# First attention and router in one walk: norms per tile, three weight buffers, part of the low halves on POOL

### What is the reference?

```python
def _L0_xattn_ref(query, key, value, w_q, w_k, w_v, mask):
    q = jnp.einsum('bsd,dh->bsh', query, w_q)
    k = jnp.einsum('bsd,dh->bsh', key, w_k)
    v = jnp.einsum('bsd,dh->bsh', value, w_v)
    scores = jnp.einsum('bqh,bkh->bqk', q, k) * scale
    scores = jnp.where(causal, scores, -jnp.inf)
    return jnp.einsum('bqk,bkh->bqh', jax.nn.softmax(scores, axis=-1), v)

def _L0_ffn_ref(x, w12, w3, gate_w):
    scores = jnp.einsum('btd,ed->bte', x, gate_w)
    topk_scores, topk_idx = jax.lax.top_k(scores, TOP_K)
    topk_probs = jax.nn.softmax(topk_scores, axis=-1)
    ...

x = x + _L0_xattn_ref(_layernorm(x, axis=-1), ctx_1024, ctx_1024, w_q, w_k, w_v, 1)
x = x + _L0_ffn_ref(_layernorm(x, axis=-1), w12, w3, gate_w)
x = x + _L1_xattn_ref(ctx_1024, _layernorm(x, axis=-1), ctx_1024, Wk, Wq, Wv)
x = x + _L1_ffn_ref(_layernorm(x, axis=-1), clip_x, clip_down, w_gate, w_up, w_down)
```

### Which lines change?

Each engine now walks over both stages at once. The statistics of a tile are taken in the walk, five steps ahead, with an aggregation on DVE and the root on POOL, which also does the first norm. The weights have three buffers in place of two (one of them in the tile that later stages the last block's weights). Of each 1536-wide low half DVE computes 1024 columns and POOL, in two passes, the other 512. Router tiles are placed beside the last four attention steps, the other ones after them; the router's low half of the rows goes to POOL. The context loads are issued by SP, in line with the weights and the quarters of x. Filler products of PE between the stages and in the router are left out. The later hunks, not shown, join or rename semaphores of later stages.

```diff
+    AHEAD, NEXT = 5, 6
+    LOW = 1024
...
+        norm_mv = take([T + NEXT, 2, 2])
+        norm_ve, norm_rs = take([T + NEXT, 2]), take([T + NEXT, 2])
...
-        raw = take([2, HALF])
...
+        raw = [stage[:, 0:HALF], region_x[:, T * D - HALF:T * D], region_x[:, T * D - 2 * HALF:T * D - HALF]]
...
+        BESIDE = {T - 4: (-3,), T - 3: (-2, -1), T - 2: (0, 1, 2), T - 1: (3, 4, 5)}
+
+        def at_once(step, stages):
+
+            for ahead, stage_of in stages:
+                t = step + ahead
+                if 0 <= t < T:
+                    stage_of(Tile(t, t % 2, t // 2))
+
+        def attention_and_router(a_stages, b_stages):
+
+            for s in range(-AHEAD, T):
+                at_once(s, a_stages)
+                for u in BESIDE.get(s, ()):
+                    at_once(u, b_stages)
+            for u in range(BESIDE[T - 1][-1] + 1, T):
+                at_once(u, b_stages)
...
-            for dst, src in ((wqT, wq0T), (wkT, wk0T), (wv, wv0)):
+            for dst, src in ((wqT, wq0T), (wkT, wk0T)):
...
-            for n in range(4):
+
+            def load_x(n):
                 some = slice(n * T // 4, (n + 1) * T // 4)
...
-            def load_weights(k):
-                at_least(sp, w_lo, k.t - 1)
-                sp.dma_start(raw[:, k.p, :], experts[k.t, :, :]).then_inc(w_in[k.p], 16)
-
-            steps(sp, T, [(2, load_weights)])
-
+            def load_context(t):
+                at_least(sp, a_s, t - 1)
+                sp.dma_start(ctT[:, t % 2, :, :],
+                             ctxT[t, :, :].rearrange("(c p) s -> p c s", p=P)).then_inc(ctx_loaded[t % 2], 16)
+
+            def load_weights(t):
+                at_least(sp, w_lo, t - 2)
+                at_least(sp, w_lo_rest, t - 2)
+                sp.dma_start(raw[t % 3], experts[t, :, :]).then_inc(w_in[t % 3], 16)
+
+            load_x(0)
+            load_context(0)
+            load_context(1)
+            for n in range(3):
+                load_x(n + 1)
+                load_weights(n)
+            for t in range(T):
+                if t + 2 < T:
+                    load_context(t + 2)
+                if t + 3 < T:
+                    load_weights(t + 3)
...
+            sp.wait_ge(w_lo_rest, T)
...
-            def load_context(k):
-                at_least(pool, a_s, k.t - 1)
-                pool.dma_start(ctT[:, k.p, :, :],
-                             ctxT[k.t, :, :].rearrange("(c p) s -> p c s", p=P)).then_inc(ctx_loaded[k.p], 16)
-
-            steps(pool, T, [(2, load_context)])
-
-
+            def norm_root(s):
+                row = s + AHEAD
+                some = slice(0 if row < T else 1, 2 if row >= NEXT else 1)
+                if row < T:
+                    pool.wait_ge(a_mv, row + 1)
+                if row >= NEXT:
+                    pool.wait_ge(a_mv2, row - NEXT + 1)
+                nc.gpsimd.tensor_scalar(norm_ve[:, row, some], norm_mv[:, row, some, 1], EPS, None,
+                                        ALU.add).then_inc(norm_v, 1)
+                pool.wait_ge(norm_v, row + 1)
+                nc.gpsimd.tensor_tensor(norm_rs[:, row, some], norm_ve[:, row, some],
+                                        minus_half[:, :].to_broadcast([P, some.stop - some.start]),
+                                        ALU.pow).then_inc(norm_r, 1)
+
+            def weights_rest(k):
+                rest = raw[k.t % 3][:, LOW:HALF]
+                pool.wait_ge(w_hi, k.t + 1)
+                nc.gpsimd.tensor_scalar(rest, rest, WS, None, ALU.mult).then_inc(pool_step, 1)
+                pool.wait_ge(pool_step, 10 + k.t + 1)
+                nc.gpsimd.tensor_tensor(w_low[:, k.t, LOW:HALF], rest, w_high[:, k.t, LOW:HALF],
+                                        ALU.subtract).then_inc(w_lo_rest, 1)
+
+            def a_norm(k):
+                at_least(pool, a_tr, k.t - 1)
+                pool.wait_ge(norm_r, k.t + 1)
+                nc.gpsimd.tensor_scalar(xn[:, k.p, :], xs[:, k.t, :], norm_mv[:, k.t, 0, 0:1],
+                                        norm_rs[:, k.t, 0:1], ALU.subtract, ALU.mult).then_inc(a_xn, 1)
+
+            def b_low(k):
+                pool.wait_ge(b_hi, k.t + 1)
+                nc.gpsimd.tensor_tensor(rows[:, k.t, D:2 * D], xn[:, k.p, :], rows[:, k.t, 0:D],
+                                        ALU.subtract).then_inc(b_lo, 1)
+
+            for s in range(-AHEAD, T):
+                at_once(s, [(4, a_norm)])
+                norm_root(s)
+                at_once(s, [(2, weights_rest)])
+                if s == T - 1:
+                    norm_root(T)
+                for u in BESIDE.get(s, ()):
+                    at_once(u, [(2, b_low)])
+            for u in range(BESIDE[T - 1][-1] + 1, T):
+                at_once(u, [(2, b_low)])
...
-            pe.wait_ge(const_ready, 1)
-
-            pe.wait_ge(w_loaded, 48)
-            pe.wait_ge(fold_loaded, 32)
+            pe.wait_ge(w_loaded, 32)
             for m in range(DC):
                 for c in range(DC):
-                    mm(bank(0)[:, m * D:(m + 1) * D], wqT[:, c, m * P:(m + 1) * P], wkT[:, c, :],
+                    mm(bank(5)[:, m * D:(m + 1) * D], wqT[:, c, m * P:(m + 1) * P], wkT[:, c, :],
                        start=(c == 0), stop=(c == DC - 1))
+            pe.wait_ge(fold_loaded, 32)
             mm(bank(1)[:, 0:P], wq1_s[:, :], wk1_s[:, :], start=True, stop=True).then_inc(folded, 1)
-            pe.wait_ge(folded_c, 1)
-            pe.wait_ge(bd_loaded, 16 * 4)
+            pe.wait_ge(const_ready, 1)
 
...
+                if k.t == 0:
+                    pe.wait_ge(folded_c, 1)
+                    pe.wait_ge(bd_loaded, 16 * 5)
...
-                at_least(pe, a_fin, k.t)
+                at_least(pe, a_f2, k.t)
...
-            steps(pe, T, [(0, attend), (2, projections), (1, prob_transpose), (3, transposes), (2, scores)])
-
-
-            pe.wait_ge(a_fin, T)
-            pe.wait_ge(w_hi, T)
-            expert_row = w_high[:, 0, 0:BLK]
-            idle_products(10, bank(7), expert_row)
...
-                    last = nc.tensor.transpose(bank(k.p)[:, c * P:(c + 1) * P],
...
-                idle_products(1, bank(7), expert_row)
...
-            steps(pe, T, [(1, b_transposes), (0, router)])
+            attention_and_router([(0, attend), (2, projections), (1, prob_transpose), (3, transposes), (2, scores)],
+                                 [(0, router), (2, b_transposes)])
+            expert_row = w_high[:, 0, 0:BLK]
...
+            for dst, src in ((wv, wv0.rearrange("(c p) h -> p c h", p=P)), (bdv[:, :], wv1_blocks),
...
-            act.copy(m0, bank(0).rearrange("p (c d) -> p c d", d=D)).then_inc(folded_c, 1)
+            act.copy(m0, bank(5).rearrange("p (c d) -> p c d", d=D)).then_inc(folded_c, 1)
...
-            roots(0)
...
             def weights_high(k):
-                act.wait_ge(w_in[k.p], (k.half + 1) * 16)
-                act.mul(w_high[:, k.t, :], raw[:, k.p, :], WS).then_inc(w_hi, 1)
-
-            steps(act, T, [(1, exps), (2, qk_copy), (2, v_copy), (1, pt_copy), (3, transposed),
-                           (2, weights_high)])
-
-            roots(1)
-
-            nc.scalar.preload_act_table(ACT.Exp)
+                act.wait_ge(w_in[k.t % 3], (k.t // 3 + 1) * 16)
+                act.mul(w_high[:, k.t, :], raw[k.t % 3], WS).then_inc(w_hi, 1)
 
             def b_high(k):
                 act.wait_ge(b_xn, k.t + 1)
+                act.wait_ge(w_lo, min(T, T - 2 + k.t // 4))
+                act.wait_ge(w_lo_rest, min(T, T - 2 + k.t // 4))
                 act.copy(rows[:, k.t, 0:D], xn[:, k.p, :]).then_inc(b_hi, 1)
+
+            def b_turned(k):
                 act.wait_ge(b_tr, k.t + 1)
                 at_least(act, b_r, k.t - 1)
-                act.copy(xT[:, k.p, 0:D], bank(k.p)[:, 0:D]).then_inc(b_f, 1)
-
-            steps(act, T, [(0, b_high)])
+                act.copy(xT[:, k.p, 0:D], bank(2 * k.p)[:, 0:D]).then_inc(b_f, 1)
+
+            attention_and_router([(1, exps), (2, qk_copy), (2, v_copy), (1, pt_copy), (3, transposed),
+                                  (2, weights_high)], [(1, b_turned), (2, b_high)])
...
-            for t in range(T):
-                if t % (T // 4) == 0:
-                    dve.wait_ge(x_loaded[t // (T // 4)], 16)
-                nc.vector.bn_stats(stat[:, t, :], xs[:, t, :]).then_inc(st0, 1)
-
-            dve.wait_ge(const_ready, 1)
-            dve.wait_ge(folded, 1)
-            stt(bdqs[:, :], bank(1)[:, 0:P], SCALE1, blocks[:, :], ALU.mult, ALU.mult)
-            nc.vector.tensor_reduce(parity[:, :],
-                                    blocks[:, :].rearrange("p (g a e) -> p a g e", a=2, e=DH)[:, :, :, 0],
-                                    axis=AX.X, op=ALU.max)
-            rstds(0, st0, T)
-
-
-            def a_norm(k):
-                at_least(dve, a_tr, k.t - 1)
-                normalise(xn[:, k.p, :], k).then_inc(a_xn, 1)
+            def a_early_stats(k):
+                if k.t % (T // 4) == 0:
```

(126 more changed lines are left out.)

### What did one profiled run look like?

How to read it: one execution, slowest core, us unless ns; L and a number is a source line. 1 busy time by engine, 2 the same in 40 slices (tenths; PEclk the granted TensorE clock), 3 DMA queues, 4 the chain that set the end, 5 groups by cost and what they waited for, 6 DMA issues and landing times.

```text
span 552.6 us, 14203 instructions
## 1 busy us (share of the span) xinstructions
PE 440.9 (80%) x5019; PEld 353.2 (64%) x5019; DVE 451.7 (82%) x997; ACT 308.1 (56%) x743; POOL 236.1 (43%) x333
## 2 busy tenths in 40 slices
PE   2487876861699999999999965988998883778684
PEld 2477775551289999999998953677777762332242
DVE  2488888678859988999889835699999987989894
ACT  2377777540034455435544551799999996365560
POOL 6011110003737555555555367488888851000044
PEclk9699999785899999999999986699999997799997
DMA  8256553140012213121231149500000000000013
GB/s 245 104 207 203 200 199 123 58 148 1 19 31 68 66 58 119 58 66 58 64 112 56 49 129 157 97 18 14 19 19 19 20 1 1 2 0 0 1 48 105
DMA packets 25505, 40.92 MB, mean 74 GB/s; under 512 B 3488, under 2 KB 20160, under 8 KB 25472
## 3 DMA queue, kind: packets, MB, share of 16 engines
q1 hardware_dynamic: 17024, 24.97, 13.8%
q0 software_dynamic: 7680, 15.47, 10.7%
q10 hardware_dynamic: 768, 0.09, 0.1%
HBM read 31.22 MB, written 9.31 MB: 73 GB/s over the span
## 4 chain that ended last, share of the span: by engine, by line
PE 38%; DVE 24%; ACT 16%; issue 12%; DMA 4%; POOL 2%; DVEq 2%; SPq 1%; ACTq 0%; POOLq 0%
PE ps L723 17%; PE ps L734 7%; ACT region_w L1057 5%; ACT region_w L1066 3%; DVE nm L1452 2%; ACT region_w L967 2%; DMA xs<-in_x 2%; DVE region_w L1556 2%; PE ps L630 2%; PE ps L635 2%; DVE region_w L1459 1%; DVE region_w L1578 1%; PE ps L604 1%; PE ps L712 1%; PE ps L805 1%
## 5 line engine op out<-in xcount | busy, mean ns | idle before, releaser
L723 PE MATMUL ps<-region_r,region_x 128*128 128x128 f16 x1872 | 112.0, 220 | 3.7 <-DVE region_x L1366 2.1
L723 PEld LDWEIGHTS ps<-region_r,region_x 128*128 128x128 f16 x1872 | 108.5, 98 | 5.8 <-issue 3.0
L1057 ACT ACTIVATE region_w<-ps,nm 128x128 f32<-128x128 f32 x256 | 77.0, 434 | 6.9 <-DVE nm L1452 6.9
L487 POOL DMA_INDIRECT planes<-region_r,dest_i x39 | 50.6, 1297 | 67.9 <-DVE region_r L1359 67.9
L995 ACT ACTIVATE region_r<-ps 128x512 f32<-128x512 f32 x39 | 23.3, 597 | 75.5 <-PE ps L723 75.5
L734 PE MATMUL ps<-region_r 128*128 128x256 f16 x468 | 57.5, 273 | 1.9 <-DVE region_r L1354 1.9
L1459 DVE TENSOR_TENSOR region_w<-ps,region_w 128x512 f16<-128x512 f32 x64 | 43.9, 685 | 6.8 <-ACT region_w L1066 4.6
L480 POOL DMA_INDIRECT xg_in<-rows_kept,source_i x39 | 40.2, 1032 | 20.2 <-issue 10.7
L734 PEld LDWEIGHTS ps<-region_r 128*128 128x128 f16 x468 | 44.1, 98 | 6.5 <-DVE region_r L1372 2.1
L1452 DVE TENSOR_REDUCE nm<-ps 128x4 f32<-128x512 f32 x64 | 43.4, 680 | 5.4 <-PE ps L805 5.4
L1066 ACT CAST region_w<-ps 128x512 f16<-128x512 f32 x64 | 42.5, 664 | 3.5 <-PE ps L815 3.4
(11 more groups left out here) (250 smaller groups left out, 1006.9 us busy)
## 6 DMA issues: line engine op xcount, KB each, us to landing
region_x<-in_experts SPq DMA_DIRECT2D x16, 768.0 KB, 4.4
xs<-in_x SPq DMA_DIRECT2D x4, 512.0 KB, 9.2
region_r<-in_ctxT POOLq DMA_DIRECT2D x16, 128.0 KB, 3.4
rows_kept<-region_x SPq DMA_DIRECT2D x16, 128.0 KB, 1.7
region_w<-in_ctxT SPq DMA_DIRECT2D x16, 128.0 KB, 2.1
out_x<-region_r SPq DMA_DIRECT2D x16, 128.0 KB, 1.7
xs<-planes POOLq DMA_DIRECT2D x2, 768.0 KB, 10.2
region_x<-planes SPq DMA_DIRECT2D x4, 256.0 KB, 3.5
```

Source lines behind the costliest of these rows:

```text
L487: pool.indirect_dma_start(out=planes[:, :], in_=y_out[:, n % 2, :], in_offset=None, out_offset=bass.IndirectOffsetOnAxis(ap=dest_i[:, n:n ...
L723: last = mm(bank(1 + 2 * k.p + n // HC)[:, n % HC * P:(n % HC + 1) * P], w[:, c, n * P:(n + 1) * P], xgT[:, k.p, (a + c) * P:(a + c + 1) * P],
L1057: last = act.activation(pr1[:, s % 2, j * P:(j + 1) * P], bank(4 + s)[:, j * P:(j + 1) * P], ACT.Exp, bias=nm1[:, s, j:j + 1])
```

### What were the times without the change?

| what | before |
|---|---|
| time, median of 3 runs | 553.58 us |
| lowest and highest | 549.74 and 557.68 us |
| profiled execution's own time | 554.48 us |
| its span | 552.6 us |
| busy in the span: PE, PEld | 440.9 us, 353.2 us |
| busy in the span: DVE, ACT, POOL | 451.7 us, 308.1 us, 236.1 us |
| mean granted clock of TensorE | 0.918 of full speed |
| DMA traffic | 40.92 MB, mean 74 GB/s |

### What was predicted before the run?

Bounds up to the router's last score at 119.9 us: late first projection, VectorE-led attention tiles, fillers and router. Savings of 8, 4.4, 6 less 2 back, and 1 were summed to 17 us: 537 us, range 528 to 546.

### What happened to the run time?

The kernel now needs 1.9% more time.

| what | before | after |
|---|---|---|
| time, median of 4 runs | 554.67 us | 564.73 us |
| lowest and highest | 549.74 and 557.68 us | 562.91 and 566.34 us |
| profiled execution's span | 552.6 us | 563.2 us |
| busy in the span: DVE, ACT, POOL | 451.7, 308.1, 236.1 us | 433.7, 302.4, 324.6 us |

The ratio of the times is 1.0189, with a 95% interval from 1.0106 to 1.0272: the change makes the kernel slower, by 1 to 3%; whether by more than 2% is open. The chain of waits of the changed kernel over its opening, in the columns of the earlier trace rows (start, duration, what ran), has the first quarter of x, the first projection and the router's last scores, which answer to those rows. Between them stand two repeats of the attention walk. The line of the ten filler products has no counterpart. L509 is line 509 of the kernel, and "issue" is time for which the chain names no wait.

The account below looks back on a forecast made before the run.

Parts of the forecast that it names:

- POOL's new work for a tile: Attention walk: norm 0.85 us, root 0.8 to 1.0 with addition, two passes up to 1.7 each; 4 to 5 us.
- level with the walk: POOL's new tile of 4 to 5 us set against attention tiles of about 4.8 us each; named as the risk.
- The strongest way to slower: POOL passes at 4.3 ns a column: about 6.5 us a tile, walk some 28 us longer, time about 564 us.
- The chance given to slower: Whole kernel: 0.08 slower, against 0.70 faster by over 2% and 0.22 within 2%.
- The first projection: Opening: with norms per tile the first quarter of x suffices; first projection near 13 us, 8 us less.
- The rest of the span behind the router: Later stages: untouched and waiting for the router, so all of the 17 us saved lies on the path.
- Filler products left out: Between attention and router: the ten filler products covering the second set of norm statistics go, 4.4 us less.
- six router tiles moved beside the last attention tiles: End of the walk: six of sixteen router tiles move beside the last attention tiles, 6 us less.
- crowding: Beside the last attention tiles: 2 us of the 6 us from moved router tiles expected back.
- where 1 was counted: Attention walk: VectorE sheds a third of the low half and one norm, takes on small statistics work; 1 us less in all.
- context transfers: Experiments' rival, attention walk: transfers queued behind the expert weights set the period; PE waited 1 to 2 us; no chance given.
- half clock: Experiments' rival: the loss is PE's half clock after 105 us, once the filler products are gone; no chance given.

### Why was the prediction wrong?

The prediction was 537 us, and the time is 564.7. Two of its terms held, one came out far smaller, and the one that it left out of its sum decided the outcome.

**The main cause.** POOL got more work per tile than the walk's period holds, and became the engine that sets it. With POOL's third of the expert weights' low halves given back to VectorE, and nothing else undone, the kernel took 539.5 us against 564.7 us: this third alone costs 25 us, and the rest of the change is worth a ratio of 0.972. With only the norm taken off POOL it took 551.7 us. The period of the walk was 5.77 us, 4.88 us with the norm taken off POOL, and 4.05 us with the third of the low halves taken off it; in the last case VectorE, busy 37.64 of 40 us, is the fullest engine.

**The step that failed.** The prediction put POOL's new work for a tile (a norm of 256 columns, a root, two passes over 512 columns) at 4 to 5 us, called that "level with the walk", and put nothing for it in the sum; the repeats of the walk grew by 15.9 us instead (67.6 to 83.5 us from the first tile's projection to the last one's). Two errors lie in that step. The yardstick was wrong: 4.8 us a tile was the mean from the first projection to the end, start-up and drain included, while the steady repeat of the kernel before was 4.54 us, so 5 us was over it already. And the tile was priced too low. These are POOL's instructions in one tile of the changed kernel (timeline: start, duration, instruction):

```profile
60.57 1.23 POOL L509 TENSOR_SCALAR region_r<-xs,region_r 128x256 f32<-128x256 f32 x1
61.88 0.23 POOL L491 TENSOR_SCALAR region_r<-region_r 128x2 f32<-128x2 f32 x1
62.19 0.72 POOL L494 TENSOR_TENSOR region_r<-region_r,minus_half 128x2 f32<-128x2 f32 x1
62.99 1.50 POOL L501 TENSOR_SCALAR region_x<-region_x 128x512 f32<-128x512 f32 x1
64.58 1.78 POOL L503 TENSOR_TENSOR region_w<-region_x,region_w 128x512 f16<-128x512 f32 x1
66.35 1.22 POOL L509 TENSOR_SCALAR region_r<-xs,region_r 128x256 f32<-128x256 f32 x1
```

The durations sum to 5.46 us, the gaps between them to 0.32. The norm took 1.23 us where 0.85 were put, from an addition over as many columns. The root with its addition (0.95) was in its range; of the two passes one was inside its bound of 1.7 (1.50) and one just over it (1.78), 3.28 together where 3.4 was the bound. Adding the prediction's own upper prices, 0.85 + 1.0 + 3.4, gives 5.25 us: the sum wasn't carried through.

**Part of the second pass is waiting for VectorE.** It took 1.78 us in the walk beside VectorE's low half, and 1.15 us late in the same kernel, when VectorE stood still:

```profile
64.12 1.23 DVE L1287 SCALAR_TENSOR_TENSOR region_w<-region_x,region_w 128x1024 f16<-128x1024 f32 x1 [0.64 <-ACT region_w L1031]
...
108.42 1.15 POOL L503 TENSOR_TENSOR region_w<-stage,region_w 128x512 f16<-128x512 f32 x1
```

Without that 0.63 us POOL would need about 5.14 us, still 0.60 more than 4.54. As an estimate from these rows, POOL's own work over 4.54 us and its waiting for VectorE each cost about 9 us over fifteen steady repeats: the own work alone would have used up the gain and left about 555 us, the time before, and the waiting makes the kernel slower than that. No run takes the waiting away alone.

**The strongest way to slower** was named with nearly the right time: POOL too slow, the walk 28 us longer, 564 us. Its mechanism was right, its rate wrong, and the time is luck: a tile priced too high and a loss at the walk's end that was not foreseen made up for each other. It took 4.3 ns a column for the passes and 6.5 us a tile (its own prices, 0.85 + 1.0 + 4.4, add up to 6.25); POOL needed 5.77. The stretch from the first projection to the end of the last attention product grew by 24.8 us all the same, 76.4 to 101.2, but only 15.9 of them lie in the repeats. The other 8.9 lie behind the last tile's projection (8.8 to 17.7 us). Router norms on VectorE are late there: VectorE stood idle for 4.36 us before 110.30, where by the code its norm waits for POOL's low half of a router row, which comes behind POOL's last passes, and two norms took 1.25 and 1.24 us beside a POOL pass. With the third of the low halves taken off POOL this stretch is 13.4 us, so about 4.3 of the 8.9 go with that third; what the other 4.6 are, no run separates. The chance given to slower, 0.08, was far too small for a price that was a guess from other shapes.

**What held.** The first projection came 7.2 us earlier (8 forecast): the first quarter of x was enough. The rest of the span behind the router stayed (432.7 and 432.3 us).

**What came out far smaller.** Filler products left out and six router tiles moved beside the last attention tiles were to save 10.4 us, less 2 for crowding. Behind the last attention product 6.6 us did go (22.1 to 15.5), but in the changed kernel more than that, 8.9 us, came back in front of it. From the last tile's projection to the end of the last router score the kernel before took 30.9 us and the changed one 33.2; with POOL relieved of the third it was 29.0, 1.9 less where 8.4 were forecast. From 120 us on the router tiles of the changed kernel follow each other every 1.17 us, with PE alone on the chain and a granted clock of 0.50:

```profile
127.03 0.65 PE ps L745 x4
127.68 0.52 PE ps L737 x2
128.20 0.65 PE ps L745 x4
```

In the kernel before a router tile took 1.03 us in the mean.

**A match that is luck.** With POOL relieved of the third the kernel came to 539.5 us, inside the range of 528 to 546 given for the full change. It is another kernel, with all of the low half on VectorE, and its gain is made up otherwise than forecast: its repeats took 5.8 us less where 1 was counted (67.6 to 61.9), and its end 1.9 less where 8.4 were.

**What wasn't the cause.** PE waited 15.1 us for context transfers, the largest named wait in its walk; with the contexts on another engine's queue these waits were gone and the time was 565.8 us. PE ran at half clock in the router (0.50) in the changed kernel and also in the one of 539.5 us, so the half clock does not tell the two apart. Filler products put back at the walk's end brought 568.8 us; the clock was full only until 112 us there, and 0.50 behind it, so the router at full clock is not tested.

### What carries over to other kernels?

Before work goes to an engine that looks idle, add up that engine's whole program for one repeat of the loop, with the gaps, and set it against the steady repeat read between two equal points of the chain of waits, not against a stage's mean. A price for an instruction that the trace doesn't have in that form is a range, and if its upper end exceeds the repeat, the excess times the number of repeats belongs in the sum. A wait that is named in many rows can be slack: in a loop that another engine sets, removing it only renames it. When two stages are made to overlap, what one stretch gains its neighbour may lose, so a forecast saving is judged between points that enclose both.

### What did the runs show that was not expected?

POOL and VectorE hold each other up. With the norm on VectorE, POOL's addition of two elements took 1.15 us in the walk beside VectorE's low half of 1024 columns, and 0.23 us in the changed kernel, where no low half ran beside it; it ended 0.08 us after the low half. With all low halves on VectorE, POOL's root that started 0.07 us after a low half of 1.76 us took 2.27 us in place of 0.72, and POOL was busy 31.89 of 40 us. The other way round, in the changed kernel a router norm on VectorE took 1.25 us beside a POOL pass (timeline; the pass ends at 101.01, the norm at 101.16), and 0.41 us later on:

```profile
99.10 1.91 POOL L503 TENSOR_TENSOR region_w<-region_x,region_w 128x512 f16<-128x512 f32 x1
...
99.91 1.25 DVE L1296 TENSOR_SCALAR region_r<-xs,region_r 128x256 f32<-128x256 f32 x1
```

The Trainium skill, page "SBUF — State Buffer", section "Who interferes with whom", says that VectorE contends with GpSimd when it reads two inputs from SBUF or runs in a two-port mode, and that whoever issues first keeps the shared ports for its whole instruction while the other waits. The addition and the router norm agree, to 0.15 us. Another pair does not: with the first norm on VectorE, that norm ran beside POOL's first pass (62.79 to 64.30), took 0.74 us in place of 0.41, and ended at 63.55, 0.75 us before the pass did. So the hold-up has to be read for each pair.

On POOL an instruction with one tensor input is not the cheap one. The pass that multiplies 512 columns by a constant took 1.50 us with VectorE at rest or busy with small instructions, the one that subtracts two tensors over 512 columns 1.15 us unhindered, and the norm of 256 columns with two scalars from memory 1.23 us. The Trainium skill, page "GPSIMD Engine Reference", section "Engine selection", calls one-input work on GpSimd roughly line-rate. VectorE's norm of 256 columns took 0.41 us; the measurement decides, 1.23 us is three times that.

PE's granted clock in the router was 0.50, its 1.2 GHz level, although PE was busy 9.88 of the 10 us from 121 to 131; in the kernel before, with fillers, it was 1.00 and 0.96 from 106 to 121 us. No run here tells why, or what the router would gain from it.
